# Mixture of experts after a convolution: the low half of the gathered rows turned by DMA

**Profiler page.** The page is one execution under the profiler, slowest core; times in us unless marked ns, Lnnn a source line. Parts: engine busy times, 40 slices in busy tenths (PEclk is TensorE's granted clock), DMA queues, the critical chain, the costliest instruction groups (busy, mean ns, idle before and its releaser), DMA issues. The chain is left out here.

```text
span 6816.3 us, 181297 instructions
## 1 busy us (share of the span) xinstructions
PE 5493.3 (81%) x64000; PEld 3856.2 (57%) x64001; DVE 4595.8 (67%) x8918; ACT 3661.3 (54%) x5995; POOL 4401.2 (65%) x3124
## 2 busy tenths in 40 slices
PE   2777777777777778788765555599999999999984
PEld 2666666666666666667655555355555555555544
DVE  6888888888888888877677777455454545445531
ACT  2666666666666666667566555444444444444431
POOL 3777777777777777789633333366666666666641
PEclk9999999999999999999866666699999999999996
DMA  6323323233232323222322222388888888888868
GB/s 135 88 78 87 86 79 88 78 88 87 78 88 78 88 77 88 70 68 76 101 100 101 97 92 95 108 175 177 177 173 172 172 171 174 174 175 175 175 128 323
DMA packets 851873, 824.25 MB, mean 121 GB/s; under 512 B 570418, under 2 KB 637106, under 8 KB 851764
## 3 DMA queue, kind: packets, MB, share of 16 engines
q1 hardware_dynamic: 727840, 507.73, 25.1%
q0 software_dynamic: 122304, 314.64, 22.8%
q10 hardware_dynamic: 1620, 0.64, 0.1%
HBM read 382.47 MB, written 440.40 MB: 121 GB/s over the span
## 5 line engine op out<-in xcount | busy, mean ns | idle before, releaser
L247 POOL TENSOR_TENSOR z<-z_leaky,z 128x1242 f16<-128x1242 f32 x512 | 1263.1, 2467 | 627.1 <-ACT z L306 627.1
L1338 POOL DMA_INDIRECT tokens<-e_y,e_scatter_ids x512 | 803.2, 1569 | 628.4 <-ACT e_y L1384 511.1
L306 ACT ACTIVATE z<-z_leaky 128x1242 f16<-128x1242 f32 x512 | 634.6, 1239 | 1053.2 <-DVE z_leaky L404 1043.0
L442 PE MATMUL z_ps<-c_up_cols_hi,v_hi 128*128 128x138 f16 (+1 forms) x5120 | 941.3, 229 | 0.0
L442 PE MATMUL z_ps<-c_up_cols_lo,v_hi 128*128 128x138 f16 (+1 forms) x5120 | 928.5, 224 | 0.0
L442 PE MATMUL z_ps<-c_up_cols_hi,v_lo 128*128 128x138 f16 (+1 forms) x5120 | 928.2, 224 | 0.0
L429 DVE SCALAR_TENSOR_TENSOR z_leaky<-z_ps,z_relu 128x828 f32<-128x828 f32 (+1 forms) x1024 | 770.5, 794 | 46.0 <-ACT z_relu L328 43.8
L1451 PE MATMUL e_h_ps<-e_xt_hi,e_w_hi 128*128 128x512 f16 x2048 | 777.2, 379 | 1.0 <-DVE e_xt_lo L1404 1.0
L1451 PE MATMUL e_h_ps<-e_xt_lo,e_w_hi 128*128 128x512 f16 x2048 | 777.2, 379 | 0.0
L1451 PE MATMUL e_h_ps<-e_xt_hi,e_w_lo 128*128 128x512 f16 x2048 | 777.2, 379 | 0.0
L442 PE MATMUL w_ps<-c_down_main_hi,z 128*128 128x64 f16 x8192 | 447.3, 194 | 396.1 <-DVE w_lo L420 380.9
(11 more groups left out here) (228 smaller groups left out, 16531.2 us busy)
## 6 DMA issues: line engine op xcount, KB each, us to landing
e_w_f<-w_dram SPq DMA_DIRECT2D x192, 512.0 KB, 5.6
normed_rows<-zeros SPq DMA_DIRECT2D x132, 576.0 KB, 4.8
tokens<-zeros SPq DMA_DIRECT2D x132, 512.0 KB, 4.8
x_ring<-x_dram SPq DMA_DIRECT2D x128, 512.0 KB, 4.1
out_dram<-out_sb SPq DMA_DIRECT2D x512, 128.0 KB, 2.0
normed_rows<-r_rows SPq DMA_DIRECT2D x28, 1152.0 KB, 4.3
r_xs<-out_dram SPq DMA_DIRECT2D x31, 1024.0 KB, 5.3
tokens<-r_xt SPq DMA_DIRECT2D x28, 1024.0 KB, 6.5
```

Of the source, the lines that this page charges most:

```text
L247: pool.tensor_tensor(ZD[1][:, o].rearrange("p a b -> p (a b)"), zk[:, o], ZD[0][:, o].rearrange("p a b -> p (a b)"), ALU.subtract).then_in ...
L306: act.activation(ZD[0][:, o].rearrange("p a b -> p (a b)"), zk[:, o], ACT.Copy).then_inc(s_zh, 1)
L442: return pe.matmul(dst, a, b, start=first, stop=False, skip_group_check=True)
L1338: pool.indirect_dma_start(xtok, bass.IndirectOffsetOnAxis(ap=scatter_ids[:, s, t:t + 1], axis=0), yb[:, s, t], None, compute_op=ALU.add).t ...
```

**Timings so far.**

| what | before |
|---|---|
| median of 3 runs | 6815.88 us (6812.35 to 6822.27) |
| profiled execution, its own time | 6817.91 us |
| its span | 6816.3 us |
| mean granted TensorE clock | 0.931 |
| busy over the span | PE 81%, DVE 67%, ACT 54%, POOL 65% |
| 5100 to 5500 us, in the expert stage | PE busy 400.00, DVE 201.50, ACT 168.65, POOL 255.47 us; granted clock 1.00; DMA share 0.82, 176 GB/s |
| 4600 to 5600 us | 29 experts (87 weight splits, 3 for each); 1,856 identity products, 231 VectorE copies of the low part of 685 ns each |

**Task.**

```python
def _moe_forward(x, gate_w, gate_b, w1, w3, w2):
    ...
    xb = jnp.zeros((E, CAP, DIM), x2.dtype).at[flat_e, pos].set(x_rep, mode='drop')
    h = jax.nn.silu(jnp.einsum('ecd,edm->ecm', xb, w1)) * jnp.einsum('ecd,edm->ecm', xb, w3)
    yb = jnp.einsum('ecm,emd->ecd', h, w2)
    y = yb.at[flat_e, pos].get(mode='fill', fill_value=0.0) * w.reshape(-1)[:, None]
    return y.reshape(T, K, DIM).sum(1).reshape(shape)
...
x = x + _L0_conv_ref(_ln_c(x), L0_conv_bias, L0_conv_up_filter, L0_conv_down_filter)
t = _to_tokens(x)
t = t + _L0_ffn_ref(_ln_t(t), L0_ffn_gate_w, L0_ffn_gate_b, L0_ffn_w1, L0_ffn_w3, L0_ffn_w2)
x = _from_tokens(t, x)
```

**Modification.** The low half of the gathered rows is turned by eight transposing DMAs of 128 x 512 float16 per expert, issued from the sync queue after the next weights' loads, from the row buffer into the buffer of turned rows. TensorE's identity products and VectorE's copies of the low half are gone. The two halves of the PSUM buffer, one for the high and one for the low part before, are now used in turn for the high part. The waits for the low part are on two new semaphores, one for each buffer.

```diff
--- before.py
+++ after.py
@@ -1261,7 +1261,8 @@
         s_w, s_whi, s_wlo = [sem(f"w_loaded{j}") for j in range(3)], sem("w_hi"), sem("w_lo")
         s_gi, s_g = sem("gather_ids_ready"), [sem("gathered0"), sem("gathered1")]
         s_si, s_sc = sem("scatter_ids_ready"), [sem("scattered0"), sem("scattered1")]
-        s_xmm, s_xhi, s_xlo, s_wc = sem("x_turned"), sem("xt_hi"), sem("xt_lo"), sem("weight_cols_ready")
+        s_xmm, s_xhi, s_wc = sem("x_turned"), sem("xt_hi"), sem("weight_cols_ready")
+        s_xlo = [sem("xt_lo0"), sem("xt_lo1")]
         s_hmm, s_silu, s_hf, s_hhi, s_hlo = (sem("h_mm"), sem("silu_done"), sem("h_ready"), sem("h_hi"),
                                              sem("h_lo"))
         s_ymm, s_ye, s_yo, s_pass = sem("y_mm"), sem("y_even"), sem("y_odd"), sem("pass")
@@ -1295,10 +1296,23 @@
 
             load(0)
 
+            def turn_lo(e, s):
+
+                sp.wait_ge(s_g[s], (e - s) * (8 * NT) + 16 * NT)
+                sp.sem_inc(s_pass, 1)
+                if not isinstance(e, int) or e >= 2:
+                    sp.wait_ge(s_hmm, (e - 1) * (2 * UNITS))
+                sp.sem_inc(s_pass, 1)
+                for t in range(NT):
+                    sp.dma_start_transpose(xt[1][:, s, :, t * P:(t + 1) * P],
+                                           rows[:, s, t, C // 2:C].bitcast(F16)).then_inc(s_xlo[s], 16)
+
             def step(e, s):
                 if exists(e + 1):
                     load(e + 1)
-
+                    turn_lo(e + 1, 1 - s)
+
+            turn_lo(0, 0)
             over_experts(sp, step)
 
         @block.gpsimd
@@ -1309,7 +1323,8 @@
                 pool.tensor_copy(gather_ids[:, s], ids[:, bass.ds(e, 1)].rearrange("p e t -> p (e t)")
                                  ).then_inc(s_gi, 1)
                 if not isinstance(e, int) or e >= 2:
-                    pool.wait_ge(s_xmm, (e - 1) * (2 * KC * NH))
+                    pool.wait_ge(s_xmm, (e - 1) * (KC * NH))
+                    pool.wait_ge(s_xlo[s], (e - s) * (8 * NT))
                     pool.wait_ge(s_wc, e - 1)
                 pool.wait_ge(s_gi, e + 1)
                 pool.sem_inc(s_pass, 1)
@@ -1356,10 +1371,10 @@
 
             def x_hi(e, s, n):
 
-                act.wait_ge(s_xmm, e * (2 * KC * NH) + 2 * n + 1)
+                act.wait_ge(s_xmm, e * (KC * NH) + n + 1)
                 if not isinstance(e, int) or e >= 2:
                     act.wait_ge(s_hmm, (e - 1) * (2 * UNITS))
-                act.activation(xt[0][:, s, n % KC, n // KC * HALF:(n // KC + 1) * HALF], x_ps[:, 0],
+                act.activation(xt[0][:, s, n % KC, n // KC * HALF:(n // KC + 1) * HALF], x_ps[:, n % 2],
                                ACT.Copy).then_inc(s_xhi, 1)
 
             def step(e, s):
@@ -1397,12 +1412,6 @@
                                          scalar=WSCALE, in1=wh[j][0][:, s], op0=ALU.mult,
                                          op1=ALU.subtract).then_inc(s_wlo, 1)
 
-            def x_lo(e, s, n):
-                dve.wait_ge(s_xmm, e * (2 * KC * NH) + 2 * n + 2)
-                if not isinstance(e, int) or e >= 2:
-                    dve.wait_ge(s_hmm, (e - 1) * (2 * UNITS))
-                dve.tensor_copy(xt[1][:, s, n % KC, n // KC * HALF:(n // KC + 1) * HALF], x_ps[:, 1]).then_inc(s_xlo, 1)
-
             def weight_col(e, s):
                 dve.wait_ge(s_g[s], (e - s) * (8 * NT) + 16 * NT)
                 if not isinstance(e, int) or e >= 2:
@@ -1415,15 +1424,11 @@
                 if exists(e + 1):
                     weight_col(e + 1, o)
                 for u in range(UNITS):
-                    if exists(e + 1):
-                        x_lo(e + 1, o, 2 * u)
                     dve.wait_ge(s_silu, e * UNITS + u + 1)
                     dve.wait_ge(s_hmm, e * (2 * UNITS) + 2 * u + 2)
                     wait(dve, s_hlo, e * UNITS + u - 1)
                     dve.scalar_tensor_tensor(out=hf[:, u % 2], in0=h_ps[:, u % 2, 1], scalar=1 / WSCALE,
                                              in1=silu[:, u % 2], op0=ALU.mult, op1=ALU.mult).then_inc(s_hf, 1)
-                    if exists(e + 1):
-                        x_lo(e + 1, o, 2 * u + 1)
                     dve.wait_ge(s_hhi, e * UNITS + u + 1)
                     half = slice(u // MC * HALF, (u // MC + 1) * HALF)
                     dve.tensor_tensor(h16[1][:, s, u % MC, half], hf[:, u % 2], h16[0][:, s, u % MC, half],
@@ -1441,8 +1446,6 @@
             for j in range(3):
                 w_lo(0, 0, j)
             weight_col(0, 0)
-            for n in range(KC * NH):
-                x_lo(0, 0, n)
             over_experts(dve, step)
 
         @block.tensor
@@ -1453,13 +1456,12 @@
             def turn(e, s, n):
 
                 half, k = n // KC, n % KC
-                for q in range(2):
-                    wait(pe, (s_xhi, s_xlo)[q], e * (KC * NH) + n)
-                    for t in range(TH):
-                        words = rows[:, s, half * TH + t, q * (C // 2):(q + 1) * (C // 2)].bitcast(F16)
-                        m = mm(x_ps[:, q, t * P:(t + 1) * P], words[:, k * P:(k + 1) * P], ident16[:],
-                               t == 0, t == TH - 1)
-                    m.then_inc(s_xmm, 1)
+                wait(pe, s_xhi, e * (KC * NH) + n - 1)
+                for t in range(TH):
+                    words = rows[:, s, half * TH + t, 0:C // 2].bitcast(F16)
+                    m = mm(x_ps[:, n % 2, t * P:(t + 1) * P], words[:, k * P:(k + 1) * P], ident16[:],
+                           t == 0, t == TH - 1)
+                m.then_inc(s_xmm, 1)
 
             def products(e, s, u, j):
 
@@ -1476,7 +1478,7 @@
                 o = 1 - s
                 pe.wait_ge(s_wlo, 3 * e + 3)
                 pe.wait_ge(s_xhi, (e + 1) * (KC * NH))
-                pe.wait_ge(s_xlo, (e + 1) * (KC * NH))
+                pe.wait_ge(s_xlo[s], (e - s) * (8 * NT) + 16 * NT)
                 if exists(e + 1):
                     pe.wait_ge(s_g[o], (e + s) * (8 * NT) + 16 * NT)
                 for u in range(UNITS):
```

**Estimate beforehand.** The prediction took TensorE to bound the expert stage. From 6816 us it took 112 for identity products, added 6 for expert 0 and a few us of contention: 6715 us, range 6695 to 7100.

**Effect.** The edit saved 1.6% of the run time.

The changed kernel takes 6709.55 us in the median of four runs (6707.19 to 6711.23) against 6815.38 us for the kernel before, measured beside it (6812.35 to 6822.27). The ratio is 0.9843, 95% interval 0.9826 to 0.9860: 106 us, or 1.6%, faster. The profiled execution took 6708.28 us, with a span of 6706.6 us.

A forecast was written before the change was run, and what follows sets the result against it.

The forecast's parts named there:

- The main cause: Expert stage: TensorE sets the pace, busy for all of 400 us; the change takes four of every eight identity products away.
- The size of the gain: Expert stage: 0.22 us saved in each of eight turns, about 1.75 us per expert, 112 us over 64 experts.
- VectorE's freed quarter: Expert stage: VectorE's eight copies per expert go too, but it is half idle and this buys nothing.
- What expert 0 pays: Start of the expert stage: only expert 0's transposes are exposed, some 6 us; later ones are hidden.
- the few us put down for contention: Added to the forecast total for contention: a few us, beside the 6 us for expert 0.
- The DMA engines' room: Expert stage: queues take 28.3 of 34.5 us; a 32.7 us step leaves 4.4, and 1 MB costs 3.6, just fitting.
- The strongest way to the slower side: Expert stage: 4,096 packets of 256 bytes at 28 ns, 7.1 us; DMA-bound 35.4 us step, about 6880 us; slower chance 0.44.

**Why the prediction was right.**

**The main cause.** The kernel is 106 us faster because TensorE, which sets the pace of the expert stage without a gap, issues 32 identity products fewer for each of 64 experts. Shown by the changed kernel with the remaining identity products done twice, so that TensorE's count is that of before: 6823.0 us, ratio 1.0005 (0.9996 to 1.0015) to the kernel before, with all else of the change still in place. The prediction named this cause. It gave a faster kernel a chance of only 0.50, because it did not know whether the DMA engines had room for the transposes.

**The size of the gain: right.** The prediction took 0.44 us for a group of eight products, halved it, and multiplied by eight groups and 64 experts: 112 us. The stretch from the first to the last product on the low half, which holds 63 of the 64 turns, became 113.8 us shorter (2205.9 to 2092.1 us). The Trainium skill, "TensorE: Matmul & The Clock Gate", section "Back-to-back issue gap", gives N / 2.4 + 2.5 ns for a single product by itself, 56 ns with N = 128, and about 81 ns for a lasting stream of weight loads and products. The trace has 0.44 us / 8 = 55 ns in a stream with a weight load for each product, so it agrees with the first and not with the second, and the measurement decides. VectorE's freed quarter was said to buy nothing, and it bought nothing: that same run with the products doubled had it just as free.

**What expert 0 pays: mis-sized.** Some 6 us were put down for the only transposes that nothing hides. The eight took 16.6 us to issue, TensorE waited 16.7 us, and the first wide product came 9.1 us later than before. The prediction showed no row for the 6 us, and the kernel before had no transposing DMA to take one from. That the forecast of 6715 us came within 6 us of the time is in part luck, as errors cancelled: 3 us more at expert 0 stood against nothing of the few us put down for contention.

**The DMA engines' room: the conclusion held, the arithmetic under it didn't.** It said: 28.3 of 34.5 us are taken, a shorter step of 32.7 us leaves 4.4 us, 1 MB costs 3.6 us by the weights' rate, so it just fits. From 4600 to 5600 us, with 29 experts before and 30.5 after, the weights' queue took 0.156 x 1000 / 29 = 5.4 us per expert before and 0.344 x 1000 / 30.5 = 11.3 us after, so the transposes cost 5.9 us, more than the 4.4 us that were left. Taking the weights' share from the run with nearly all transposes left out (0.147) makes it 6.5 us. Added to the 28.6 us of packet time per expert before (67.3 + 15.6% of 1,000 us, by 29), 5.9 us give a step of 34.5 us and no gain at all. So the conclusion was luck as far as this sum goes. The transposes fitted for two reasons. The gathers' and scatters' packets shrank in turn, from 206 to 185 ns each. And the DMA share is no measure of what is left: with eight plain copies of the same size added to each expert it stood at 1.11, with 248 GB/s, and TensorE never idled from 4600 to 5600 us. With nearly all transposes left out the time was 6712.5 us, ratio 0.9845 against 0.9843 with them: where they stand, they are free.

**The strongest way to the slower side** was 4,096 packets of 256 bytes per expert at 28 ns each, 7.1 us, and so a step of 35.4 us bound by DMA. The count was about right, 172776 / 30.5 - 38458 / 29 = 4,339 packets more per expert. They cost 5.9 us, 5.9 x 16 / 4339 = 22 ns each, or 24 ns with the 6.5 us above. The step bound by DMA did not come, because the other packets gave way and because packet time doesn't add up to a limit at a share of 1.0. The Trainium skill, "DMA: Bandwidth & Descriptors", section "Why small descriptors are slow (HBM only)", says that transfers from SBUF to SBUF escape the penalty of small descriptors. The 22 to 24 ns here against 28 ns in the first stage, whose small packets go to or from DRAM, point that way, but weakly: a packet's time moves by as much with its neighbours, 206 to 185 ns in the other queue, and no run sets the two side by side.

**How near the edge it was.** There is one, it belongs to the transposes, and the prediction did not weigh it: the queue that issues them. With eight per expert the sync queue still waits for 563 of 1,000 us. With twelve the kernel took 6789.6 us, and TensorE lost 53 us in four rare waits between 4600 and 6700 us. With sixteen it took 7285.2 us: the transposes held the queue for 910 of 1,000 us, about 39 us per expert, it waited for only 23 us, and TensorE was idle a fifth of the time. With eight turned and eight copied plainly it took 6745.7 us, and the queue waited for 243 us. Why a transpose holds the queue longer when there are sixteen was not settled, and no run moved transposes to another queue. The Trainium skill, "Advanced Engine Details and Errata", section "X-Bar Transpose (TRN2)", says that such transposes are as fast as regular DMAs. With eight per expert the kernel's time does not contradict it; the pair of 7285.2 us with the second eight turned and 6745.7 us with them plain does, and the measurement decides.

**What to carry to other kernels.**

Where one engine is busy without a gap at its full clock, work taken off it is worth its issue time (here 0.055 us a product, 32 a step), and here the work taken off VectorE was worth nothing; the run that puts the same number of instructions back is the proof. A DMA share near 1.0 is no proof of a full DMA system: look whether the pacing engine waits, and whether packets of the other queue grew or shrank. Look too at how long the queue that issues the transfers is held in a step. Move turns to DMA only as many as the step hides with room to spare, issue them a step ahead, and count the first step's in full, since nothing hides them.

**What was not expected of the hardware.**

- The summed packet time of 16 engines passes their span: a share of 1.11 with TensorE never waiting from 4600 to 5600 us, at 248 GB/s, against 0.82 at 176 GB/s before.
- A transposing DMA of 128 x 512 float16 holds the sync queue for 1.33 us in the median (1.20 at least, 4.01 at most in the changed kernel). In the run with eight turned and eight copied plainly, a transpose held it for 1.49 us in the median and a plain copy of the same rows for 0.97 us.
- Past some rate of transposes the loss is not smooth: at twelve per expert four waits of 13 us on average between 4600 and 6700 us, at sixteen 11 waits with 195 us in 1,000 us, with the sync queue itself waiting for only 23 us of them.
